# Attention scores of 1024 keys from seven block products instead of eight

**Profile.** One profiled execution on the slowest core, in us unless ns is written; L12 is line 12 of the kernel. 1 busy time (PEld: TensorE's weight loads), 2 busy tenths in 40 slices (PEclk: granted clock), 3 DMA queues, 4 the chain that ended last, 5 costly groups with the idle time before them and its releaser, 6 DMA issues.

```text
span 1311.1 us, 15891 instructions
## 1 busy us (share of the span) xinstructions
PE 1261.6 (96%) x6066; PEld 1039.5 (79%) x6066; DVE 667.9 (51%) x1087; ACT 425.0 (32%) x682; POOL 98.1 (7%) x149
## 2 busy tenths in 40 slices
PE   6999999999999999999999999999999999999971
PEld 5888888888888888888888888888888887788750
DVE  5342345445444544554453545445454348558887
ACT  3221223242222224232322322232332235655531
POOL 3000000000000000000000000000010114133332
PEclk9999999999999999999999999999999999999985
DMA  5221112213122312323131223213213111000001
GB/s 197 96 96 64 65 64 99 95 64 128 64 102 89 128 64 71 121 75 117 64 128 64 96 96 111 81 64 124 85 65 147 46 64 32 1 1 1 1 1 65
DMA packets 15979, 102.95 MB, mean 79 GB/s; under 512 B 2113, under 2 KB 2241, under 8 KB 4161
## 3 DMA queue, kind: packets, MB, share of 16 engines
q1 hardware_dynamic: 15936, 102.38, 21.3%
HBM read 100.28 MB, written 2.10 MB: 78 GB/s over the span
## 4 chain that ended last, share of the span: by engine, by line
PE 93%; DVE 4%; POOL 1%; ACT 1%; issue 0%; DMA 0%; DVEq 0%; POOLq 0%
PE psum L1218 77%; PE psum L1520 4%; PE psum L1504 3%; PE psum L1314 2%; PE psum L1485 2%; PE psum L1477 1%; PE psum L1484 1%; PE psum L1227 1%; PE psum L1440 0%; PE psum L1252 0%; POOL slot L365 0%; DVE xres L1211 0%; ACT slot L433 0%; DVE xs L1096 0%; ACT oacc L448 0%
## 5 line engine op out<-in xcount | busy, mean ns | idle before, releaser
L1218 PE MATMUL psum<-slot,xT 128*128 128x512 f32 x2016 | 463.9, 390 | 0.1
L1218 PEld LDWEIGHTS psum<-slot,xT 128*128 128x128 f32 x2016 | 377.4, 188 | 78.3 <-DVE oacc L769 0.4
L1218 PE MATMUL psum<-slot,qT 128*128 128x512 f32 x1824 | 426.3, 391 | 0.0
L1218 PEld LDWEIGHTS psum<-slot,qT 128*128 128x128 f32 x1824 | 339.8, 188 | 69.3
L433 ACT CAST slot<-raw 128x2048 fp32r<-128x2048 f32 x91 | 170.6, 1909 | 283.9 <-PE psum L1218 272.0
L658 DVE TENSOR_TENSOR slot<-raw,slot 128x2048 fp32r<-128x2048 f32 x89 | 202.3, 2289 | 60.1 <-ACT slot L433 60.0
L769 DVE SCALAR_TENSOR_TENSOR oacc<-oacc,alpha_o,psum 128x512 f32<-128x512 f32 x136 | 101.3, 746 | 175.3 <-PE psum L1218 175.3
L1218 PE MATMUL psum<-xT,slot 128*128 128x512 f32 x744 | 172.3, 391 | 0.6 <-POOL slot L365 0.6
L1218 PEld LDWEIGHTS psum<-xT,slot 128*128 128x128 f32 x744 | 138.9, 188 | 30.0 <-POOL slot L365 1.0
L742 DVE TENSOR_REDUCE rmax<-psum 128x1 f32<-128x512 f32 x68 | 46.9, 690 | 215.6 <-PE psum L1218 215.6
L485 ACT ACTIVATE prob<-psum,nbias 128x512 f32<-128x512 f32 x68 | 47.3, 696 | 186.3 <-DVE nbias L749 186.3
(11 more groups left out here) (179 smaller groups left out, 724.7 us busy)
## 6 DMA issues: line engine op xcount, KB each, us to landing
raw<-in_keys_dram SPq DMA_DIRECT2D x32, 1024.0 KB, 4.8
raw<-in_values_dram SPq DMA_DIRECT2D x32, 1024.0 KB, 4.8
raw<-in_wq_dram SPq DMA_DIRECT2D x4, 1024.0 KB, 6.8
raw<-in_wk_dram SPq DMA_DIRECT2D x4, 1024.0 KB, 4.8
raw<-in_wv_dram SPq DMA_DIRECT2D x4, 1024.0 KB, 4.8
raw<-in_wo_dram SPq DMA_DIRECT2D x4, 1024.0 KB, 4.8
raw<-in_sv_dram SPq DMA_DIRECT2D x4, 1024.0 KB, 4.8
raw<-in_sq_dram SPq DMA_DIRECT2D x4, 1024.0 KB, 5.0
```

Source lines behind the costliest of these rows:

```text
L1218: ins = nc.tensor.matmul(dst, st(a), mov(c), start=first and n == 0, stop=last and n == 2)
```

**Old kernel.**

- median of 3 runs: 1312.06 us (1310.61 to 1313.13)
- span of the profiled execution: 1311.1 us
- PE busy: 1261.6 us (96%), 6066 matmuls
- DVE busy: 667.9 us (51%)
- ACT busy: 425.0 us (32%)
- chain that ended last: PE 93%, of it L1218 (`mm3`) 77% of the span
- the 91 casts of 128x2048 on ACT: 170.6 us, mean 1909 ns
- the 89 lows of 128x2048 on DVE: 202.3 us, mean 2289 ns
- the 136 output sums on DVE: 101.3 us, mean 746 ns

**Reference program.**

```python
def _L0_xattn_ref(x, mask, k_cache, v_cache, wq, wk, wv, wo):
    q = jnp.einsum('bsd,ed->bse', x, wq)
    k = jnp.concatenate([k_cache, jnp.einsum('bsd,ed->bse', x, wk)], axis=1)
    v = jnp.concatenate([v_cache, jnp.einsum('bsd,ed->bse', x, wv)], axis=1)
    scores = jnp.einsum('bqd,bkd->bqk', q, k) / math.sqrt(q.shape[-1])
    attn = jax.nn.softmax(scores, axis=-1)
    out = jnp.einsum('bqk,bkd->bqd', attn, v)
    return jnp.einsum('bqd,ed->bqe', out, wo)
# then: x + this, layer norm, local attention with 16 heads (_L0_attn_ref), table layer (_L0_ffn_ref)
```

**Patch.** The scores of 512 queries and 1024 keys are a product of two matrices of 2 x 2 blocks (256 queries or 512 keys, by 512 features). They are made by the seven products of Winograd's form of Strassen's scheme: four sums of blocks of q (made once), four sums of blocks of keys (for each group), and the results put together in PSUM and in `sp`. A product is 24 matmuls. The 16 blocks from memory become 8 groups of 1024 keys; the kernel's own 512 keys stay as they were, with eight. With values, a PSUM bank now adds up 1024 keys before it goes to `oacc`, so each group has 8 output sums. The factors take ten buffers of 128x2048 (the place of `xres` among them, so x is loaded again at the end), and from group 1 on the buffers have other numbers (`MOVED`). The hardware loops are written out.

```diff
+F11, FT1, FT2, F21, FT3, F22, FT4 = range(7)
+K_LO = {F11: 0, FT1: 5, FT2: 6, F21: 3, FT3: 2, F22: 4, FT4: 7}
+K_HI = {F11: 1, FT1: 8, FT2: 9, F21: 0, FT3: 1, F22: 5, FT4: 8}
+MOVED = (6, 4, 9, 7, 0, 3, 1, 8, 2, 5)
+V_LO, V_HI = (1, 9, 7, 8), (6, 4, 1, 5)
+X_BANK, Y_BANK, Z_BANK = 0, 2, 4
...
 SyncE: loads
+            def scores_loads(g, more=True):
+                values_beside(g, FT2, 0)       # waits k_used[FT2] of group g, loads values 0 of g-1
+                values_beside(g, F21, 2)
+                values_beside(g, FT3, 1)
+                if more:
+                    sp.wait_ge(k_used[F22], 2 * (g + 1))
+                    key(g + 1, 3)
+                values_beside(g, FT4, 3)
+                if more:
+                    for u, n in ((1, 0), (2, 1), (3, 2)):
+                        sp.wait_ge(v_used, 16 * (g - 1) + 4 * u)
+                        key(g + 1, n)
...
 ScalarE
+            def pair_exp(g, pair):
+                act.wait_ge(pair_bias, 2 * g + pair + 1)
+                for m in range(2):
+                    q = 2 * pair + m
+                    for half in range(2):
+                        at = sp[:, q, half * T:(half + 1) * T]
+                        nc.scalar.activation(at, psum[:, X_BANK + m, :] if pair and not half else at, ACT.Exp,
...
+            def scores_and_values(g, more=True):
+                scores_copies(g)      # hi of FT2, 21, T3, 22, T4; copies of first parts from PSUM; turns
+                value_hi(g - 1, 0, lambda e: e.wait_ge(k_used[F21], 2 * (g + 1)))
+                pair_exp(g, 0)
+                value_hi(g - 1, 1, lambda e: e.wait_ge(k_used[FT3], 2 * (g + 1)))
+                pair_exp(g, 1)
+                value_hi(g - 1, 2, lambda e: e.wait_ge(v_used, 16 * (g - 1) + 4))
+                value_hi(g - 1, 3, lambda e: e.wait_ge(k_used[FT2], 2 * (g + 1)))
+                if more:
+                    hi11(g + 1, lambda e: e.wait_ge(v_used, 16 * (g - 1) + 8))
+                    hi_sum(FT1, g + 1, lambda e: e.wait_ge(k_used[FT4], 2 * (g + 1)))
...
 VectorE
+            def key_sum(f, a, b, out):
+                V.tensor_tensor(out, a, b, ALU.add).then_inc(k_sum[f], 1)
+            def merge(g, f, m, q, half, bank0, kept, done):
...
+                V.tensor_tensor(at, psum[:, bank0 + m, :], at, ALU.add).then_inc(done, 1)
...
+            def scores_sums(g):
+                sum4(g, ...)
+                if g >= 2:
+                    half_turn(g - 1, 1, 0)
+                    half_turn(g - 1, 1, 1)
+                key_lo(FT2, g)
...
+                sum3(g)
...
+                key_lo(F21, g)
...
+                key_lo(FT3, g)
+                key_lo(F22, g)
+                c11(g, 0)
+                key_lo(FT4, g)
+                c11(g, 1)
+                extreme(g, 0, 0, c11_done, ALU.max, c11_max)
...
+                for m in range(2):
+                    c22(g, m)
+                extreme(g, 2, 1, c22_done, ALU.min, c22_min)
+            def scores_and_values(g, more=True):
+                take_alpha(g - 1)
+                scores_sums(g)
+                value_lo(g - 1, 0)
+                c12(g)
+                pair_min(g, 0)
+                value_lo(g - 1, 1)
+                c21(g)
+                pair_min(g, 1)
+                value_lo(g - 1, 2)
+                row_sums(g)
+                for q in range(NT):
+                    out_add(g - 1, 0, q)
+                value_lo(g - 1, 3)
+                if more:
+                    sum1(g + 1, lambda e: e.wait_ge(k_used[F22], 2 * (g + 1)))
+                    key_lo(F11, g + 1)
+                    sum2(g + 1, lambda e: e.wait_ge(v_used, 16 * (g - 1) + 12))
...
+                out_add(g - 1, 1, 0)
+                half_turn(g, 0, 0)
+                half_turn(g, 0, 1)
+                if more:
+                    key_lo(FT1, g + 1)
...
 TensorE
+            def product(g, f, bank0, first=False, freed=None, amid=None):
+                pe.wait_ge(k_lo[f], g + 1)
+                for m in range(2):
+                    if freed:
+                        freed(m)
+                    for a, b in ((0, 1), (1, 0), (0, 0)):
+                        for c in range(4):
+                            ins = nc.tensor.matmul(psum[:, bank0 + m, :], q_part(f, a, c, m),
+                                                   half_rows(k_buf(g, (K_LO if b else K_HI)[f]), c),
...
+                    ins.then_inc(k_used[f], 1)
+                    if amid:
+                        amid(m)
+            def x_free(g):
+                return lambda m: pe.wait_ge(p_ready, NT + 8 * g) if m == 0 else None
+            def first_product(g, amid=None):
+                product(g, F11, X_BANK, first=True, freed=x_free(g), amid=amid)
+            def second_product(g):
+                product(g, FT1, Z_BANK, first=True, freed=lambda m: z_free(g) if m == 0 else None)
+            def other_products(g, amid=None):
+                product(g, FT2, X_BANK, freed=lambda m: pe.wait_ge(kept_a, 2 * g + m + 1), amid=amid)
...
+                product(g, F21, Y_BANK, first=True)
+                product(g, FT3, X_BANK, freed=lambda m: pe.wait_ge(kept_b, 2 * g + m + 1))
+                product(g, F22, Z_BANK, freed=lambda m: pe.wait_ge(kept_d, 2 * g + m + 1))
+                product(g, FT4, X_BANK, freed=lambda m: pe.wait_ge(c22_done, 2 * g + m + 1))
...
+            first_product(first_scores_group)
+            pe.wait_ge(q_lo_ready, 4)
+            second_product(0)
+            other_products(0)
+            second_product(1)
+            pe.wait_ge(c11_done, 2)
+            first_product(1, lambda m: [half_turn(0, 0, kt) for kt in range(4)] if m == 0 else None)
+            other_products(1, lambda m: [half_turn(0, 1, kt) for kt in (2 * m, 2 * m + 1)])
+            group_values(0)
+            def scores_and_values(g):
+                first_product(g, lambda m: [half_turn(g - 1, 1, kt) for kt in (2 * m, 2 * m + 1)])
+                second_product(g)
+                other_products(g)
+                group_values(g - 1)
+            for g in range(2, NG - 1):
+                scores_and_values(g)
```

More of the change, by code:

```diff
@@ L20 @@
 P = 128
+KB = 1024
 T = 512
@@ L25 @@
 KV = 8192
-NB = KV // T
+KG = 1024
+NG = KV // KG
 HALF = 512
@@ L268, in _ @@
                 weight(WV + i, wv, i)
[L270 to L287, removed]
+            def load(buf, src, full):
+                sp.dma_start(raw_buf(buf), src).then_inc(full, 16)
+            def key(g, n):
+                load(k_buf(g, K_LO[(F11, FT3, F21, F22)[n]]), k_in[g, n], k_full[n])
@@ new lines, in value, with values_beside @@
+            def value(g, u, bufs=V_LO):
+                load(bufs[u], v_in[g, u], v_full[u])
+            consumed(sp, 10)
+            key(0, 0)
+            consumed(sp, 11)
+            key(0, 1)
+            key(0, 2)
+            sp.wait_ge(pv_ready, 4)
+            key(0, 3)
+            sp.wait_ge(k_used[FT2], 2)
+            key(1, 0)
+            key(1, 1)
+            sp.wait_ge(k_used[F21], 2)
+            key(1, 3)
+            sp.wait_ge(k_used[FT4], 2)
+            key(1, 2)
+            def values_beside(g, f, u):
+                sp.wait_ge(k_used[f], 2 * (g + 1))
+                value(g - 1, u)
@@ new lines, in _ @@
+            scores_loads(1)
+            for g in range(2, NG - 1):
+                scores_loads(g)
+            scores_loads(NG - 1, more=False)
+            last = NG - 1
+            for u in (0, 1):
+                sp.wait_ge(v_hi[u], last)
+                value(last, u, V_LO_END)
+            for u in (2, 3):
+                sp.wait_ge(v_used, 16 * (last - 1) + 12)
+                sp.wait_ge(v_hi[u], last)
+                value(last, u, V_LO_END)
+            sp.wait_ge(v_used, 16 * last)
@@ L288, in _ @@
+            for t in (0, 1):
+                sp.dma_start(xres[:, t, :], x_in[t * P:(t + 1) * P, :]).then_inc(x_full[t], 16)
+            for i in range(2):
+                weight(WO + i, wo, i)
+            sp.wait_ge(v_used, 16 * last + 12)
+            for t in (2, 3):
+                sp.dma_start(xres[:, t, :], x_in[t * P:(t + 1) * P, :]).then_inc(x_full[t], 16)
+            for i in range(2, 4):
                 weight(WO + i, wo, i)
@@ L474, in _, with softmax @@
                 weight(n, n % 2, n - 1)
[L476 to L488, removed]
+            def softmax(q):
+                act.wait_ge(bias_ready, q + 1)
+                nc.scalar.activation(sp[:, q, 0:T], psum[:, q, :], ACT.Exp, bias=nbias[:, q:q + 1], scale=X_SCALE,
+                                     accum_out=rsum[:, q, 0:1]).then_inc(p_ready, 1)
                 nc.scalar.activation(alpha[:, q:q + 1], nprev[:, q:q + 1], ACT.Exp, bias=nbias[:, q:q + 1],
@@ L507, in _ @@
             weight(WV + 3, 1, WV + 2)
-            weight(K0, 0, WV + 3)
             for t in range(NT):
-                turn(T_P + t, t)
+                turn(T_P + t, t, 4 + t % 2)
                 v_self(1, t)
[L512 to L521, removed]
```

(291 more changed lines are left out.)

402 lines of the change are left out of this document (248 added, 154 removed).

**After the run.**

| | before | after |
|---|---|---|
| median | 1312.55 us (1310.61 to 1313.13, 4 runs) | 1274.24 us (1273.83 to 1274.55, 4 runs) |
| span of the profiled execution | 1311.1 us | 1272.5 us |

A forecast was written before the change was run, and what follows sets the result against it. The prediction took TensorE to bound the kernel where the change acts: 1312.1 us less 43.5 for fewer matmuls plus 6 for the edges gives 1274.5 us, with a range of 1268.5 to 1285.

The forecast's parts named there:

- The main cause: TensorE, each group of 1024 keys: 24 score matmuls fewer at 0.2267 us take off 5.44 us, 43.5 us in eight groups.
- VectorE pays: VectorE, each group: lows and key sums 34.3 us, passes over 512 columns 19.6 us; with small ones some 55 of 85 us.
- Each low half is ready one to several us before its product.: VectorE's queue once the groups run: low halves come before their products; key sums and value halves hide under products before them.
- The edges: What does not hide, after group 0, in the first group's lows and at the last group and output: 6 us together.
- The first product of group 1: After group 0, it waits for the exponentials of rows 256 to 511, with one product of 5.4 us as cover; about 3 us.
- just in time, 0 to 3 us: First group: its lows are made just in time for their products, costing 0 to 3 us.
- The last group and the output's turn: At the end, turned probabilities and the output's turns wait for ScalarE and VectorE with little beside them: 1 to 3 us.
- The way to the other side: VectorE's fixed order: a late load or release leaves TensorE waiting 6.5 us a group, 52 us, ending at 1320; slower 0.05.

**Why the prediction was right, and which terms were mis-sized.**

The forecast was 1274.5 us (1268.5 to 1285); measured were 1274.24 us, down from 1312.55. The direction and the mechanism were right. The total is closer than its smaller terms are, and that is in part luck: their errors went both ways.

- **The main cause: 24 score matmuls fewer in each of eight groups.** The forecast priced one at 0.2267 us, from 96 in 21.76 us, and took 5.44 us off each group, 43.5 in all, because TensorE had no idle time and full clock in the loop. In the trace after, a group takes 85.2 us where two blocks took 90.7, and TensorE has no idle time over five groups. With one product issued twice in every group, and so as many score matmuls as before, the kernel took 1318.13 us, 43.9 more, and a group 90.68 us. So the fewer matmuls make the whole gain; all else in the change, taken together, costs 5.6 us (1318.1 against 1312.6).
- **VectorE pays, but is hidden.** Forecast some 55 us of 85 a group; measured 272.9 us in 425.45, 55 a group. With one more pass of 2.3 us ahead of each of the four key sums the groups in steady run grew by 0.3 us of the 9.2 us added. The first two groups did not hide it: they lost some 12 us, and the kernel took 1288.73.
- **"Each low half is ready one to several us before its product."** Too small for the factors, and it looked at the wrong thing. In the trace after, the lows of keys end about 5 us (product FT2: at 504.3 for a start at 509.5) to over 10 us before their products. The tightest link is one that the forecast does not name: the low of a turned probability tile, which stands behind a key sum and sets free the bank of TensorE's next turn. Delayed by 2.3 us it cost 0.3, so it has some 2 us to spare. Three passes (6.9 us) ahead of that sum cost 6.4 to 6.9 us in each of six groups, 4.6 of wait and the rest by a lower clock, and the kernel took 1329.48 us, slower than before the change. The same passes behind that sum and two such lows cost 2.2 us a group: 1302.84 us.
- **The edges, forecast 6 us together.** Measured 5.3 us more of waits than before. The parts differ. The first product of group 1 was to wait about 3 us for exponentials; it waited 0.97. The chain behind group 0's last product (two maxima, the bias, four exponentials) ended at 242.9 us, 6.4 after that product ended, with 5.4 of another product to cover it; this term was mis-sized. Group 0's lows were "just in time, 0 to 3 us": no wait in group 0, but 1.3 us for one low in group 1, whose queue also holds eight turned tiles. The last group and the output's turn, 1 to 3 us: 0.9, 1.5 and 0.6 more than before, 3.0 us.
- **The way to the other side** was VectorE's order holding up each group by 6.5 us, for 1320 us. It did not happen, but the kernel can be brought to it: the three passes in the tightest place cost up to 6.9 us a group. About 2 us more of VectorE's work there begin to cost time, and 6.9 us cost 55.2 us, more than the 38.3 that the change brought.
- **The second part of the change**, the renamed buffers that let group 1's factors be made during group 0, was not priced alone. With group 1's keys loaded only after group 0's products, and the buffers as they are, the kernel took 1292.8 us (1291.4 and 1294.3): without the overlap 18.6 us are lost, half of what the change brings. A kernel without the renaming was not tried.

**What to carry to other kernels.**

Where TensorE runs without idle time at full clock, price a change by its number of matmuls at the cadence of start to start (0.2267 us here, not the 0.39 us of one), and then look only at where the pipeline starts and ends. To judge whether another engine's added work hides, go through everything that stands behind it in that engine's queue, releases of PSUM banks too and not only factors: here the least time to spare (2 us) decided, not the busy share (55 of 85 us). Put small releases ahead of large passes; moving three passes of 2.3 us behind a key sum and two such lows gave back 26.6 us.

**What the runs showed of the hardware.**

A wait of TensorE could cost more than its length. Where VectorE was given more work, the granted clock stayed at 1.00 in waits of 1.7 and 2.3 us, and the products behind them kept their pace (5.73 us for the 24 matmuls behind 1.68 us). It fell in waits of 3.66, 4.60 and 5.79 us, and only behind waits of 4.57 and 5.15 us. The stretches just behind these waits show 0.50, the 1.2 GHz level, and it was 1.00 again 3 to 5 us after the wait's end. The lower clock added 1.3 us to 3.66, 2.2 to 4.60, 1.6 to 5.15 and 1.9 to 5.79, so it did not grow with the wait. The length alone does not decide: where group 1's keys were loaded late, a wait of 15.8 us added 1.7 us, and one of 2.06 us, 7 us behind it, added 1.6 more, though the clock was back at 1.00 when it began. The Trainium skill ("TensorE: Matmul & The Clock Gate", What's actually happening) has the same two levels, with the lower one after idling. These runs agree: their stretches behind the waits show 0.50, those before them 1.00.
